# Attention on one NeuronCore: the relative term of the six widest steps made for 256 columns and added on VectorE

## The chip, the cores and the metric

The kernel runs on one core of one Trainium2 chip. The metric is the device time of one execution in microseconds (us). The five engines of the core work in order, each on its own queue, and meet at semaphores: TensorE (PE, with its weight loads as PEld), VectorE (DVE), ScalarE (ACT), GpSimd (POOL) and SyncE (SP), which issues the DMAs.

## The reference, cut to what matters

A hybrid block on x of 4 x 512 x 128: attention with relative positions, a mixture layer, a state-space mixer, a mixture layer again. Only the attention is touched:

```python
qx, kx, vx = split_head(x @ Wq.T), split_head(x @ Wk.T), split_head(x @ Wv.T)   # 16 heads of 8
ns = jnp.arange(n) + (MAXLEN - n)                  # n = 512, MAXLEN = 256: the first half is negative
ex = rel_embed[ns].reshape(n, NH, HD).transpose(1, 0, 2)
srel = srel_skew(jnp.einsum('bhnd,hmd->bhnm', qx, ex))
qk = (jnp.einsum('bhnd,bhmd->bhnm', qx, kx) + srel) * inv_dim
atten = jax.nn.softmax(qk - mask, axis=-1)         # causal mask
out = jnp.einsum('bhnm,bhmd->bhnd', atten, vx)
```

Negative indices wrap, so the relative embedding repeats with a period of 256 positions: the relative term of a query for the key 256 positions earlier is the same number.

## The kernel before, in words

`project` makes queries, keys and values. `attend` is the stage in question. `mix` is all that follows. In `attend` the 16 heads run two to a pass (eight passes, `PASSES`), one after the other, and a head is 16 steps (`TILES`). Step n of a head takes 32 queries of all 4 batches, which fill 128 partitions, against the first 32(n+1) keys, so the width grows from 32 to 512 columns. A step goes through these stations:

- PE `scores`: the relative term as fp32 matmuls (L601, four column groups of 32, two instructions each), the products of queries and keys as bf16 matmuls into the same bank (L607), the causal mask on the last 32 columns (L611). There are four score banks.
- DVE `row_max` (L526): the negated maximum of the row, read from PSUM.
- ACT `probabilities` (L567): exp(score - maximum), PSUM to SBUF (`pr`).
- PE `turn` (L621): transposes of `pr`, one for each 128 keys, into one of two banks; DVE copies out the even steps (L532), ACT the odd ones (L573).
- PE `values` (L635), once in four steps: the turned probabilities times the values, into the head's output bank (two such banks, one for each head of a pass).
- At the end of a head: DVE `out_copy` (L536), PE `turn_out` (L642), DVE `finish` (L541, L544).

Each engine runs a list of steps written out by hand (`step`), with fixed lags. On PE a pair of steps is: scores of an even step, scores of the odd one, then `values` of the step four back (PV = 4) if it ends a row, then the turns of the two steps before the pair (TURN = 2), then `turn_out` six back. A score bank is free when the exponential of the step four back is done. The lists are the same for all heads; the first steps stand ahead of a loop and the last pass behind it. SP loads the next pass's operands of a head once that head's scores are done, and POOL spreads its queries (L499); both run far ahead of their use.

Of the kernel before, what the change touches and what calls it, by code (L numbers as in the profile page):

```python
# [20 lines left out]
P = 128  # L21
# [12 lines left out]
HP = 2  # L34
# [141 lines left out]
class AttentionBuffers:  # L176

    def __init__(self, nc, sem, mem):
        def tmp(name, shape, dt=fp32):
            return mem.enter_context(nc.sbuf_tensor(name, shape, dt))  # L180
        self.v_all = tmp("v_all", [P, NB * NT, D])
        self.msel, self.mneg = tmp("msel", [P, P], bf16), tmp("mneg", [P, TQ], bf16)
        self.rel = [tmp(f"rel{i}", [P, EEW]) for i in range(HP)]
        self.qr = [tmp(f"qr{i}", [P, NB, N]) for i in range(HP)]
        self.qd = [tmp(f"qd{i}", [P, N // QB, NB * QB]) for i in range(HP)]
        self.ks = [tmp(f"ks{i}", [2 * KROWS, 2, N], bf16) for i in range(HP)]
        self.qs = [tmp(f"qs{i}", [2 * KROWS, 2, 2 * N], bf16) for i in range(HP)]
# [5 lines left out]
        self.negm = tmp("negm", [P, HP * TILES])  # L193
# [214 lines left out]
def attend(nc, sem, bank, cst, ident, relx, v_all, o_all, q_parts, k_parts, q_late, a, x_all, w, w_ok):  # L408
# [17 lines left out]
    negm, ot, rec, q_in = a.negm, a.ot, a.rec, a.q_in  # L426

    ready = [sem(f"b_head_in{i}") for i in range(HP)]
    qd_ok, vh_ok = sem("b_queries"), sem("b_values")
# [1 line left out]
    tr_ok = sem("b_turned")  # L431
    ev = [sem("b_turned_copied_by_vector"), sem("b_turned_copied_by_scalar")]
    pv_ok = sem("b_out")
    ot_ok, ott_ok, rec_ok, o_ok = sem("b_out_copied"), sem("b_out_turned"), sem("b_recip"), sem("b_out_done")

    S_BANKS, T_BANKS = 4, 2
    s_bank, t_bank, o_banks = bank[0:S_BANKS], bank[S_BANKS:S_BANKS + T_BANKS], bank[6:6 + HP]
    assert STEPS % S_BANKS == STEPS % T_BANKS == 0

    def where(m):  # L440
# [35 lines left out]
    with nc.Block() as block:  # L476
# [41 lines left out]
        def _(dve):  # L518

            for i in range(HP):  # L520
                nc.vector.memset(ot[i][:, :], 0.0).then_inc(o_ok, 1)

            def row_max(it, m):
                n = m % TILES
                dve.wait_ge(s_ok, it * STEPS + m + 1)
                nc.vector.tensor_reduce(negm[:, m % STEPS:m % STEPS + 1], s_bank[m % S_BANKS][:, 0:(n + 1) * TQ], AX.X, ALU.max,  # L526
                                        negate=True).then_inc(max_ok, 1)
# [5 lines left out]

            def out_copy(it, h):
                dve.wait_ge(pv_ok, it * HP * NT + (h + 1) * NT)
                nc.vector.tensor_copy(ot[h % HP][:, :], o_banks[h % HP][:, :]).then_inc(ot_ok, 1)  # L536

            def finish(it, h):
                dve.wait_ge(ott_ok, it * HP + h + 1)
                turned = o_banks[h % HP][:, :].rearrange("p (t b v) -> p t b v", t=NT, b=NB)  # L540
# [22 lines left out]
        def _(act):  # L563
            def probabilities(it, m):
                n = m % TILES
                act.wait_ge(max_ok, it * STEPS + m + 1)
                nc.scalar.activation(pr[n][:, 0:(n + 1) * TQ], s_bank[m % S_BANKS][:, 0:(n + 1) * TQ], ACT.Exp,  # L567
                                     bias=negm[:, m % STEPS:m % STEPS + 1]).then_inc(p_ok, 1)

            def turned_copy(it, m):  # L570
# [2 lines left out]
                nc.scalar.activation(pt[t][:, :, r, :], t_bank[m % T_BANKS][:, 0:(t + 1) * P].rearrange("p (j m) -> p j m", m=P),  # L573
                                     ACT.Copy).then_inc(ev[1], 1)

            def step(it, m):
# [6 lines left out]

        @block.tensor
        def _(pe):
            def scores(it, m):
                i, n, t, r = where(m)
                w = (n + 1) * TQ
                s = s_bank[m % S_BANKS]
                if n == 0:  # L590
                    pe.wait_ge(ready[i], (it + m // STEPS) * 16 * LOADS + 16 * (LOADS - 1))
                    pe.wait_ge(qd_ok, it * 2 * HP + m // TILES * 2 + 1)
                if n == FIRST * QB // TQ:
                    pe.wait_ge(qd_ok, it * 2 * HP + m // TILES * 2 + 2)
                if m >= S_BANKS:
                    pe.wait_ge(p_ok, it * STEPS + m - S_BANKS + 1)
                for k in range(2):
                    first = n * TQ + k * QB
                    for c in range(2):
                        row = 64 * k + 32 * c  # L600
                        nc.tensor.matmul(s[row:row + 32, 0:w], qd[i][:, first // QB, 32 * c:32 * c + 32],  # L601
                                         rel[i][:, N - first:N - first + w], start=True, stop=False, skip_group_check=True)
                for k in range(2):
                    first = n * TQ + k * QB
                    for c in range(2):
                        row = 64 * k + 32 * c
                        nc.tensor.matmul(s[row:row + 32, 0:w], qs[i][:, c, 2 * first:2 * first + 2 * QB], ks[i][:, c, 0:w],  # L607
                                         start=False, stop=False, skip_group_check=True)
# [15 lines left out]
            def values(it, m):  # L624

                i, n, t, r = where(m)
                if t == 0:
                    pe.wait_ge(vh_ok, it * HP + m // TILES + 1)
                    pe.wait_ge(o_ok, it * HP + m // TILES + 1)
                for k in (m - 1, m):  # L630
                    pe.wait_ge(ev[k % 2], it * STEPS // 2 + k // 2 + 1)
                for j in range(t + 1):
                    keys = pt[t][:, j, :, :].rearrange("p r (k b a) -> p (r k) b a", b=NB, a=QB)
                    for b in range(NB):
                        last = nc.tensor.matmul(o_banks[i][VW * b:VW * b + VW, t * P:(t + 1) * P], vh[i][:, b * NT + j, :],  # L635
                                                keys[:, :, place(b), :], start=(j == 0), stop=(j == t), skip_group_check=True)
                last.then_inc(pv_ok, 1)

            def turn_out(it, h):
                pe.wait_ge(ot_ok, it * HP + h + 1)  # L640
                for t in range(NT):
                    last = nc.tensor.transpose(o_banks[h % HP][:, t * P:(t + 1) * P], ot[h % HP][:, t * P:(t + 1) * P], ident)  # L642
                last.then_inc(ott_ok, 1)

            def step(it, m):
                if due(it, m):
                    scores(it, m)
                if m % 2 == 0:
                    return
                if due(it, m - PV) and ends_row(m - PV):  # L650
                    values(it, m - PV)
                for k in (m - TURN - 1, m - TURN):
# [1089 lines left out]
```

## Time and profile before

| | us |
|---|---|
| three runs | 675.52, 670.81, 672.01 (median 672.01) |
| the profiled execution | 670.72 |
| its span | 668.8 |
| attention, first score matmul to the last instruction of `finish` | 53.4 to 370.2 |
| busy in the span: PE, DVE, ACT, POOL | 567.6, 434.5, 327.6, 193.4 |

Busy PE time is a union of matmuls whose ends are modelled: a matmul's duration includes its way through the array, while the next one already streams. What a matmul costs the PE is therefore read from the start of one group to the start of the next. Behind the attention lie some 300 us of other stages that the change does not touch.

### The profile page before, as it was taken

What the parts mean: (1) busy time and instruction counts of PE and PEld (TensorE: products, weight loads), DVE (VectorE), ACT (ScalarE), POOL (GpSimd) and SP (SyncE); (2) the same over time, 40 slices, a digit from 0 to 9 for tenths busy, and PEclk for the clock granted to TensorE, in tenths of its full rate; (3) what the DMA queues carried; (4) which work ended last, traced back from release to release, by engine and by line L of the source; (5) the groups of instructions that cost most, each with busy time, mean ns of one, the idle gap of its engine ahead of it and who ended that gap; (6) DMA issues with size and microseconds to landing.
All of it is one profiled execution on the core that took longest, in us unless ns stands there. A gap on an engine that the chain in (4) does not pass through costs nothing. (4 is left out here: it accounts for less than half of the span.)

```text
span 668.8 us, 21773 instructions
## 1 busy us (share of the span) xinstructions
PE 567.6 (85%) x8300; PEld 361.0 (54%) x8300; DVE 434.5 (65%) x1241; ACT 327.6 (49%) x689; POOL 193.4 (29%) x165
## 2 busy tenths in 40 slices
PE   4608899999999999999999596958959869879786
PEld 2305566666666666666665554635646436456562
DVE  6524555666666665666665557857975796869767
ACT  2514455555555555555554422755732425567433
POOL 4025202222221222322200413005832331038412
PEclk9858999999999999999999887888997996979969
DMA  8972432244444323444400211110000100010001
GB/s 214 271 218 70 117 82 85 71 108 115 114 108 99 88 71 93 115 115 110 104 19 1 61 54 53 53 28 13 3 1 0 36 2 0 16 22 3 2 0 33
DMA packets 39957, 46.28 MB, mean 69 GB/s; under 512 B 6976, under 2 KB 31600, under 8 KB 39904
## 3 DMA queue, kind: packets, MB, share of 16 engines
q1 hardware_dynamic: 39904, 45.57, 25.5%
q8 instruction: 33, 0.54, 0.3%
q14 instruction: 20, 0.16, 0.1%
HBM read 38.35 MB, written 7.21 MB: 68 GB/s over the span
## 5 line engine op out<-in xcount | busy, mean ns | idle before, releaser
L567 ACT ACTIVATE pr<-psum,negm 128x32 f32<-128x32 f32 (+15 forms) x256 | 122.0, 487 | 128.1 <-DVE negm L526 125.2
L601 PE MATMUL psum<-rel,qd 128*32 128x32 f32 (+15 forms) x2048 | 163.3, 404 | 19.4 <-DMA qs<-q_parts 19.4
L526 DVE TENSOR_REDUCE negm<-psum 128x1 f32<-128x32 f32 (+15 forms) x256 | 111.5, 441 | 92.1 <-PE psum L611 86.8
L499 POOL TENSOR_TENSOR qd<-qr,cst 128x512 f32<-128x512 f32 (+1 forms) x32 | 76.2, 2381 | 243.4 <-PE psum L635 183.6
L621 PE MATMUL psum<-cst,pr 128*128 128x128 f32 x640 | 98.6, 285 | 0.5 <-DVE pt L532 0.4
L621 PEld LDWEIGHTS psum<-cst,pr 128*128 128x128 f32 x640 | 68.0, 141 | 21.1 <-issue 12.7
L532 DVE COPY pt<-psum 128x128 f32<-128x128 f32 (+3 forms) x128 | 62.2, 486 | 24.0 <-PE psum L621 23.8
L607 PE MATMUL psum<-ks,qs 96*32 96x32 bf16 (+15 forms) x1024 | 77.3, 284 | 0.0
L573 ACT ACTIVATE pt<-psum 128x128 f32<-128x128 f32 (+3 forms) x128 | 55.5, 433 | 27.3 <-PE psum L621 26.3
L1468 PE MATMUL psum<-ex_sb,c_xnT 128*128 128x512 f32 x128 | 61.7, 632 | 3.4 <-DVE res L1015 3.4
L601 PEld LDWEIGHTS psum<-rel,qd 128*32 128x32 f32 x2048 | 40.6, 111 | 44.2 <-DMA qs<-q_parts 19.6
L1015 DVE SCALAR_TENSOR_TENSOR res<-psum,onehot,res 128x128 f32<-128x128 f32 x192 | 51.8, 342 | 10.1 <-PE psum L1468 5.8
L635 PE MATMUL psum<-pt,vh 128*32 128x128 f32 x1280 | 47.2, 274 | 4.3 <-issue 2.0
L611 PE MATMUL psum<-mneg,msel 128*32 128x32 bf16 x1024 | 50.9, 180 | 0.0
L611 PEld LDWEIGHTS psum<-mneg,msel 128*32 128x32 bf16 x1024 | 30.7, 100 | 32.3 <-issue 26.5
L607 PEld LDWEIGHTS psum<-ks,qs 96*32 96x32 bf16 x1024 | 30.3, 98 | 29.8 <-issue 23.0
L890 POOL TENSOR_TENSOR lm<-lm,gm 128x1024 f32<-128x1024 f32 x16 | 37.7, 2358 | 27.0 <-ACT lm L1358 27.0
L1468 PEld LDWEIGHTS psum<-ex_sb,c_xnT 128*128 128x128 f32 x128 | 25.3, 206 | 34.0 <-issue 23.9
L635 PEld LDWEIGHTS psum<-pt,vh 128*32 128x32 f32 x1280 | 31.7, 110 | 8.7 <-issue 5.3
L1282 ACT ACTIVATE weighed<-psum,onehot 128x128 f32<-128x128 f32 x64 | 17.4, 382 | 29.9 <-DVE onehot L999 16.0
L1039 DVE SCALAR_TENSOR_TENSOR xbc<-psum,cw_sb,xbc 128x511 f32<-128x511 f32 (+2 forms) x36 | 26.7, 746 | 3.8 <-ACT xbc L1315 2.9
L881 POOL TENSOR_TENSOR c_turned<-xd,dec 128x256 f32<-128x256 f32 x16 | 10.1, 629 | 63.3 <-ACT dec L1348 63.3
(178 smaller groups left out, 791.3 us busy)
## 6 DMA issues: line engine op xcount, KB each, us to landing
qr<-q_late SPq DMA_DIRECT2D x16, 768.0 KB, 6.7
rel<-in_relx SPq DMA_DIRECT2D x16, 272.0 KB, 5.8
qr<-q_late SPq DMA_DIRECT2D x16, 256.0 KB, 4.1
q_parts<-qpt SPq DMA_DIRECT2D x12, 256.0 KB, 4.0
qs<-q_parts SPq DMA_DIRECT2D x16, 192.0 KB
cum_l<-in_head_sel SPq DMA_DIRECT2D x8, 376.0 KB
qs<-q_parts SPq DMA_DIRECT2D x16, 128.0 KB
k_parts<-kpt SPq DMA_DIRECT2D x12, 128.0 KB, 4.2
```

The lines of the kernel that those rows point to most:

```text
L499: nc.gpsimd.tensor_tensor(qd[i][:, blocks, :].rearrange("p k (b a) -> p b k a", a=QB), qr[i][:, :, :].rearrange("p b (k a) -> p b k a", a= ...
L526: nc.vector.tensor_reduce(negm[:, m % STEPS:m % STEPS + 1], s_bank[m % S_BANKS][:, 0:(n + 1) * TQ], AX.X, ALU.max, negate=True).then_inc(m ...
L532: nc.vector.tensor_copy(pt[t][:, :, r, :], t_bank[m % T_BANKS][:, 0:(t + 1) * P].rearrange("p (j m) -> p j m", m=P)).then_inc(ev[0], 1)
L567: nc.scalar.activation(pr[n][:, 0:(n + 1) * TQ], s_bank[m % S_BANKS][:, 0:(n + 1) * TQ], ACT.Exp, bias=negm[:, m % STEPS:m % STEPS + 1]).t ...
L573: nc.scalar.activation(pt[t][:, :, r, :], t_bank[m % T_BANKS][:, 0:(t + 1) * P].rearrange("p (j m) -> p j m", m=P), ACT.Copy).then_inc(ev[ ...
L601: nc.tensor.matmul(s[row:row + 32, 0:w], qd[i][:, first // QB, 32 * c:32 * c + 32], rel[i][:, N - first:N - first + w], start=True, stop=F ...
L607: nc.tensor.matmul(s[row:row + 32, 0:w], qs[i][:, c, 2 * first:2 * first + 2 * QB], ks[i][:, c, 0:w], start=False, stop=False, skip_group_ ...
L611: last = nc.tensor.matmul(s[32 * c:32 * c + 32, w - TQ:w], a.msel[:, 32 * c:32 * c + 32], a.mneg[:, :], start=False, stop=True, skip_group ...
L621: last = nc.tensor.transpose(t_bank[m % T_BANKS][:, j * P:(j + 1) * P], pr[n][:, j * P:(j + 1) * P], ident)
L635: last = nc.tensor.matmul(o_banks[i][VW * b:VW * b + VW, t * P:(t + 1) * P], vh[i][:, b * NT + j, :], keys[:, :, place(b), :], start=(j == ...
L1015: nc.vector.scalar_tensor_tensor(out=res[:, n, :], in0=bank[2 + u % EX_BANKS][:, e * D:(e + 1) * D], scalar=onehot[:, n, k * E // 2 + e:k ...
L1468: nc.tensor.matmul(bank[2 + u % EX_BANKS], tile(n), w.ex[:, 4 * k:4 * k + 4, :].rearrange("p e d -> p (e d)"), start=True, stop=True).then ...
```

## The change

The six widest steps of a head (n = 10 to 15, `WIDE` = 10) no longer build the relative term in the score bank. PE makes it for 256 columns only, for both steps of a pair, into one bank (`r_bank`). ACT copies that bank to SBUF (`rr`, a ring of four). DVE adds it to the products and takes the maximum in one kind of instruction (`tensor_tensor_reduce`, with a negated sum and a minimum): first for the keys beyond the last 288, with the last of the 256 columns once more (the period), then for the last 288 with the first minimum as its start value. The sum is written to `pr`, and the exponential reads it there. The last 32 columns get their relative term from PE as before. Before and after the first passes stands a one-element memset, and the second pass waits for the first on DVE's own semaphore.

The order changes too: PE makes the scores of a pair as one block, wide pairs with both relative terms first; ACT's exponentials lag one pair (EXP = 2), the turns two pairs (TURN = 4), `values` 6, `turn_out` 8; on DVE the second half of a wide odd step comes behind the copy of a turned step; a score bank of a wide step is free when DVE is through with it; one output bank serves both heads.

```diff
-    TURN, PV, TURN_OUT = 2, 4, 6
+    EXP, TURN, PV, TURN_OUT = 2, 4, 6, 8
...
+            for r in range(4):
+                nc.gpsimd.memset(rr[:, r, MAXLEN:], 0.0).then_inc(tail_ok, 1)
...
+            def wide_max(it, m):
+                pair = (m, m + 1)
+                dve.wait_ge(s_ok, it * STEPS + m + 2)
+                dve.wait_ge(rc_ok, wide_pairs(it, m))
+                nc.vector.memset(gap[:, 0:1], 0.0)
+                for k in pair:
+                    n, w = k % TILES, (k % TILES + 1) * TQ
+                    nc.vector.tensor_tensor_reduce(out=pr[n][:, 0:w - SPAN], in0=s_bank[k % S_BANKS][:, 0:w - SPAN],
+                                                   in1=rr[:, k % R_RING, MAXLEN - (w - SPAN):MAXLEN], scale=-1.0, scalar=float(-NEG * 10),
+                                                   op0=ALU.add, op1=ALU.min, accum_out=negl[:, k % STEPS:k % STEPS + 1]).then_inc(first_ok, 1)
+                dve.wait_ge(first_ok, 2 * wide_pairs(it, m))
+                nc.vector.memset(gap[:, 1:2], 0.0)
+
+            def last_max(it, k):
+                n, w = k % TILES, (k % TILES + 1) * TQ
+                nc.vector.tensor_tensor_reduce(out=pr[n][:, w - SPAN:w], in0=s_bank[k % S_BANKS][:, w - SPAN:w],
+                                               in1=rr[:, k % R_RING, :], scale=-1.0, scalar=negl[:, k % STEPS:k % STEPS + 1],
+                                               op0=ALU.add, op1=ALU.min, accum_out=negm[:, k % STEPS:k % STEPS + 1]).then_inc(max_ok, 1)
...
             def step(it, m):
-                if due(it, m):
+                early = m % 2 and m % TILES >= WIDE
+                if due(it, m) and not early:
                     row_max(it, m)
                 if m % 2:
...
                     if due(it, m - TURN - 1):
                         turned_copy(it, m - TURN - 1)
+                    if due(it, m) and early:
+                        row_max(it, m)
...
+            def relative_copy(it, m):
+                act.wait_ge(r_ok, wide_pairs(it, m))
...
+                nc.scalar.activation(rr[:, m % R_RING:m % R_RING + 2, 0:MAXLEN], r_bank[:, :].rearrange("p (r w) -> p r w", r=2), ACT.Copy).then_inc(rc_ok, 1)
+
             def step(it, m):
-                if due(it, m):
-                    probabilities(it, m)
+                if m % 2 == 0 and m % TILES >= WIDE and due(it, m):
+                    relative_copy(it, m)
+                if due(it, m - EXP):
+                    probabilities(it, m - EXP)
                 if m % 2 and due(it, m - TURN):
                     turned_copy(it, m - TURN)
...
+            def scores(it, pair):
+                wide = pair[0] % TILES >= WIDE
+                if wide:
+                    for m in pair:
+                        relative(it, m)
+                for m in pair:
+                    enter(it, m)
+                    if not wide:
+                        relative(it, m)
+                    products(it, m)
```

`enter` holds the waits ahead of a score bank, `relative` the L601 matmuls (256 columns into `r_bank` in wide steps), `products` those of L607, the 32-column relative term of a wide step, and L611.

## Rows read from the trace of the kernel before

**Rows 1.** Busy time by stretch: stretch, length, busy us (x instructions) by engine, granted clock, DMA.

```profile
150.00:250.00 100.00, 99.49 (x1984) 64.29 (x1976) 61.89 (x156) 55.32 (x125) 25.03 (x15) 1.00 0.38 98
```

**Rows 2.** Timeline of all engines: start us, length, engine, line, operation, [idle before].

```profile
207.22 1.04 PE L601 MATMUL psum<-rel,qd 128*32 128x512 f32 x8
...
208.08 0.40 PE L607 MATMUL psum<-ks,qs 96*32 96x512 bf16 x4
...
208.30 0.20 PE L611 MATMUL psum<-mneg,msel 128*32 128x32 bf16 x4
...
208.33 0.84 PE L635 MATMUL psum<-pt,vh 128*32 128x128 f32 x24
208.56 0.69 DVE L526 TENSOR_REDUCE negm<-psum 128x1 f32<-128x512 f32 x1 [0.45 <-PE psum L611]
...
209.10 1.09 PE L621 MATMUL psum<-cst,pr 128*128 128x128 f32 x8
...
209.80 0.69 DVE L532 COPY pt<-psum 128x512 f32<-128x512 f32 x1 [0.55 <-PE psum L621]
...
210.13 0.27 PE L601 MATMUL psum<-rel,qd 128*32 128x32 f32 x8
...
210.21 0.20 PE L607 MATMUL psum<-ks,qs 96*32 96x32 bf16 x4
...
210.41 0.20 PE L611 MATMUL psum<-mneg,msel 128*32 128x32 bf16 x4
...
210.55 1.09 PE L621 MATMUL psum<-cst,pr 128*128 128x128 f32 x8
...
211.68 0.60 ACT L573 ACTIVATE pt<-psum 128x512 f32<-128x512 f32 x1 [0.40 <-PE psum L621]
...
212.12 0.20 PE L611 MATMUL psum<-mneg,msel 128*32 128x32 bf16 x4
...
212.42 1.08 PE L635 MATMUL psum<-pt,vh 128*32 128x128 f32 x32
```

**Rows 3.** Groups of VectorE instructions by line and shape: busy us, mean ns of one.

```profile
L532 DVE COPY pt<-psum 128x384 f32<-128x384 f32 x32 | 17.7, 552 | 5.6 <-PE psum L621 5.6
L1157 DVE TENSOR_TENSOR st<-sm,psum 128x256 f32<-128x256 f32 x24 | 10.1, 421 | 0.8
L1039 DVE SCALAR_TENSOR_TENSOR xbc<-psum,cw_sb,xbc 128x510 f32<-128x510 f32 x12 | 9.0, 749 | 0.4
L1015 DVE SCALAR_TENSOR_TENSOR res<-psum,onehot,res 128x128 f32<-128x128 f32 x192 | 51.8, 342 | 10.1 <-PE psum L1468 5.8 <-POOL res L868 3.9 <-DVE onehot L999 0.2
L972 DVE MEMSET c_spare<- 1x1 f32 x8 | 0.5, 59 | 0.0
```

**Rows 4.** Timeline of VectorE in a later stage: six of L1015 in a row.

```profile
539.88 1.64 DVE L1015 SCALAR_TENSOR_TENSOR res<-psum,onehot,res 128x128 f32<-128x128 f32 x6
```

**Rows 5.** Groups of ScalarE instructions by line and shape.

```profile
L573 ACT ACTIVATE pt<-psum 128x384 f32<-128x384 f32 x32 | 15.6, 486 | 1.0
L567 ACT ACTIVATE pr<-psum,negm 128x448 f32<-128x448 f32 x16 | 10.2, 634 | 6.4 <-DVE negm L526 6.4
```

**Rows 6.** Timeline of the end of the attention.

```profile
362.72 0.20 PE L611 MATMUL psum<-mneg,msel 128*32 128x32 bf16 x4
...
364.22 0.69 DVE L532 COPY pt<-psum 128x512 f32<-128x512 f32 x1 [0.55 <-PE psum L621]
...
365.06 1.06 PE L621 MATMUL psum<-cst,pr 128*128 128x128 f32 x8 [0.44 <-DVE pt L532]
...
369.48 0.26 DVE L541 RECIPROCAL rec<-psum 128x16 f32<-128x16 f32 x1 [0.75 <-PE psum L642]
369.77 0.48 DVE L544 TENSOR_TENSOR o_all<-psum,rec 128x32 f32<-128x32 f32 x4
```

**Rows 7.** Busy time by stretch around the one long idle stretch of TensorE.

```profile
78.00:80.00 2.00, 0.04 (x4) 0.07 (x6) 0.44 (x2) 0.82 (x2) 2.00 (x1) 1.00 0.33 123
80.00:84.00 4.00, 4.00 (x45) 1.95 (x45) 0.88 (x2) 0.88 (x2) 1.11 (x2) 0.57 0.14 55
```

More of the change, by code:

```diff
@@ L192, in __init__ @@
         self.pt = [tmp(f"pt{t}", [P, t + 1, PER, P]) for t in range(NT)]
-        self.negm = tmp("negm", [P, HP * TILES])
+        self.rr = tmp("rr", [P, 4, MAXLEN + TQ])
+        self.negm, self.negl = tmp("negm", [P, HP * TILES]), tmp("negl", [P, HP * TILES])
+        self.gap = tmp("gap", [1, 2])
         self.ot = [tmp(f"ot{i}", [P, N]) for i in range(HP)]
@@ L425, in attend @@
     rel, qr, qd, ks, qs, vh, pr, pt = a.rel, a.qr, a.qd, a.ks, a.qs, a.vh, a.pr, a.pt
-    negm, ot, rec, q_in = a.negm, a.ot, a.rec, a.q_in
+    rr, gap, negm, negl, ot, rec, q_in = a.rr, a.gap, a.negm, a.negl, a.ot, a.rec, a.q_in
     ready = [sem(f"b_head_in{i}") for i in range(HP)]
@@ L433, in attend, with wide_pairs @@
     pv_ok = sem("b_out")
+    tail_ok = sem("b_no_relative_for_own_keys")
+    first_ok, r_ok, rc_ok = sem("b_max_of_first_keys"), sem("b_relative"), sem("b_relative_copied")
     ot_ok, ott_ok, rec_ok, o_ok = sem("b_out_copied"), sem("b_out_turned"), sem("b_recip"), sem("b_out_done")
     S_BANKS, T_BANKS = 4, 2
-    s_bank, t_bank, o_banks = bank[0:S_BANKS], bank[S_BANKS:S_BANKS + T_BANKS], bank[6:6 + HP]
+    s_bank, t_bank, r_bank, o_bank = bank[0:S_BANKS], bank[S_BANKS:S_BANKS + T_BANKS], bank[6], bank[7]
+    WIDE = MAXLEN // TQ + 2
+    SPAN = MAXLEN + TQ
+    WIDES = TILES - WIDE
+    R_RING = 4
+    def wide_pairs(it, m):
+        return (it * HP + m // TILES) * (WIDES // 2) + (m % TILES - WIDE) // 2 + 1
     assert STEPS % S_BANKS == STEPS % T_BANKS == 0
@@ L566, in probabilities @@
                 act.wait_ge(max_ok, it * STEPS + m + 1)
+                if n >= WIDE:
+                    nc.scalar.activation(pr[n][:, 0:(n + 1) * TQ], pr[n][:, 0:(n + 1) * TQ], ACT.Exp,
+                                         bias=negm[:, m % STEPS:m % STEPS + 1], scale=-1.0).then_inc(p_ok, 1)
+                    return
                 nc.scalar.activation(pr[n][:, 0:(n + 1) * TQ], s_bank[m % S_BANKS][:, 0:(n + 1) * TQ], ACT.Exp,
@@ L585, in _, with enter @@
         def _(pe):
-            def scores(it, m):
+            def enter(it, m):
                 i, n, t, r = where(m)
-                w = (n + 1) * TQ
-                s = s_bank[m % S_BANKS]
                 if n == 0:
@@ L595, in scores, with relative @@
                 if m >= S_BANKS:
-                    pe.wait_ge(p_ok, it * STEPS + m - S_BANKS + 1)
+                    freed = max_ok if (m - S_BANKS) % TILES >= WIDE else p_ok
+                    pe.wait_ge(freed, it * STEPS + m - S_BANKS + 1)
+            def relative(it, m):
+                i, n, t, r = where(m)
+                if n >= WIDE and m % 2 == 0 and wide_pairs(0, m) > 1:
+                    pe.wait_ge(rc_ok, wide_pairs(it, m) - 1)
+                w = (n + 1) * TQ
+                lo, hi = (w - SPAN, w - TQ) if n >= WIDE else (0, w)
+                to = r_bank[:, m % 2 * MAXLEN:(m % 2 + 1) * MAXLEN] if n >= WIDE else s_bank[m % S_BANKS]
                 for k in range(2):
@@ L600, in scores, with products @@
                         row = 64 * k + 32 * c
-                        nc.tensor.matmul(s[row:row + 32, 0:w], qd[i][:, first // QB, 32 * c:32 * c + 32],
-                                         rel[i][:, N - first:N - first + w], start=True, stop=False, skip_group_check=True)
+                        last = nc.tensor.matmul(to[row:row + 32, 0:hi - lo], qd[i][:, first // QB, 32 * c:32 * c + 32],
+                                                rel[i][:, N - first + lo:N - first + hi], start=True, stop=n >= WIDE, skip_group_check=True)
+                if n >= WIDE and m % 2:
+                    last.then_inc(r_ok, 1)
+            def products(it, m):
+                i, n, t, r = where(m)
+                w = (n + 1) * TQ
+                s = s_bank[m % S_BANKS]
                 for k in range(2):
@@ L607, in scores @@
                         nc.tensor.matmul(s[row:row + 32, 0:w], qs[i][:, c, 2 * first:2 * first + 2 * QB], ks[i][:, c, 0:w],
-                                         start=False, stop=False, skip_group_check=True)
+                                         start=n >= WIDE, stop=False, skip_group_check=True)
+                if n >= WIDE:
+                    for k in range(2):
+                        first = n * TQ + k * QB
+                        for c in range(2):
+                            row = 64 * k + 32 * c
+                            nc.tensor.matmul(s[row:row + 32, w - TQ:w], qd[i][:, first // QB, 32 * c:32 * c + 32],
+                                             rel[i][:, N - first + w - TQ:N - first + w], start=False, stop=False, skip_group_check=True)
                 for c in range(4):
@@ L634, in values @@
                     for b in range(NB):
-                        last = nc.tensor.matmul(o_banks[i][VW * b:VW * b + VW, t * P:(t + 1) * P], vh[i][:, b * NT + j, :],
+                        last = nc.tensor.matmul(o_bank[VW * b:VW * b + VW, t * P:(t + 1) * P], vh[i][:, b * NT + j, :],
                                                 keys[:, :, place(b), :], start=(j == 0), stop=(j == t), skip_group_check=True)
@@ L641, in turn_out @@
                 for t in range(NT):
-                    last = nc.tensor.transpose(o_banks[h % HP][:, t * P:(t + 1) * P], ot[h % HP][:, t * P:(t + 1) * P], ident)
+                    last = nc.tensor.transpose(o_bank[:, t * P:(t + 1) * P], ot[h % HP][:, t * P:(t + 1) * P], ident)
                 last.then_inc(ott_ok, 1)
             def step(it, m):
-                if due(it, m):
-                    scores(it, m)
                 if m % 2 == 0:
                     return
+                if due(it, m):
+                    scores(it, (m - 1, m))
                 if due(it, m - PV) and ends_row(m - PV):
```

14 lines of the change are left out of this document (11 added, 3 removed).

## The prediction

> **What bounds the kernel now.** The busy times by stretch come first: in the middle of the attention PE is busy 99.49 of 100 us at full clock (1.00), DVE 61.89 and ACT 55.32 [rows 1]. The reader is to see one engine without gaps and two that wait for it, so a microsecond taken off PE is a microsecond gained, as long as no other queue then holds PE up. The timeline of one head comes next, since starts give what each group costs PE and which engine answers how late. The groups by shape give what DVE and ACT pay for an instruction; the end of the attention shows what PE loses when it does wait.
>
> **What PE saves.** The relative term of 512 columns lasts from 207.22 to 208.08, 0.86 us, that of 32 columns from 210.13 to 210.21, 0.08 [rows 2]: 1.625 ns a column. A wide step of width w now makes 256 columns and, apart, 32: it saves 1.625 ns x (w - 256) and pays 0.08 more. The widths 352 to 512 exceed 256 by 1056 columns in all: 1.72 - 6 x 0.08 = **1.24 us a head**. The extra 32-column group is bounded by 0.05 (32 columns streaming only) and 0.16 (twice the row, should its eight weight loads not hide): 1.42 to 0.76.
>
> One present wait goes: the last row's `values` could start 0.03 after the mask (208.30 to 208.33), at 212.15, but starts at 212.42, when ACT's copy of step 15 (211.68 + 0.60) has landed: 0.27 lost [rows 2]. With `values` a pair later, the scores between are those of steps 4 and 5, 128 columns more than those of 2 and 3, at some 2.0 ns a column (relative term and product) 0.26 us: the copy is just in time. I take **0.26** off; bounds 0 and 0.27.
>
> **What is added, and who covers it.** The three ACT copies a head of 512 columns, some 0.60 each [rows 2], and the DVE work lie on engines with a third of their time free [rows 1], so as a sum they cost nothing; what counts is what stands behind them in the queue. The narrow steps of the next head are short on PE while DVE still works on the widest pair, so I walk through pair (14,15). N is the start of the mask of step 15.
>
> - PE: turns start N + 0.14 (210.41 to 210.55); six transposes of steps 10 and 11, at six eighths of 209.10 to 210.13, take 0.77; scores of steps 0 and 1 take 0.28 to their mask (210.13 to 210.41), then 0.03 [rows 2]. At **N + 1.22** PE wants `values` of step 11, and behind it the turn of step 12, which both need DVE's copy of step 10.
> - DVE starts at N + 0.26 (208.30 to 208.56) [rows 2]. In its queue: a memset, the first passes of 192 and 224 columns, a wait for itself, a memset, the last pass of step 14 over 288 columns, and only then that copy. A plain two-input pass of 256 columns takes 0.421; with a per-partition scalar 128 take 0.342 and 510 take 0.749, 1.065 ns a column [rows 3]. So the first passes are 0.353 and 0.387, the last one 0.512, the copy 0.552, a memset 0.06 [rows 3]. Neighbours without a wait overlap by (6 x 0.342 - 1.64) / 5 = 0.08 [rows 4]; a wait for oneself costs 0.03 (369.48 + 0.26 to 369.77) [rows 6]. The trace has no instruction that also gives out an accumulated value; I bound its readout by 0 and by 0.15, what a 256-column pass takes beyond its columns, and take 0.06, the memset, which also writes one element and reads no tensor. Sum: 0.06 + 0.353 + 0.387 - 0.08 + 0.12 + 0.03 + 0.06 + 0.512 + 0.06 + 0.552 - 0.08 = 1.97. The copy ends at N + 2.23; PE moves 0.15 after a copy (364.91 to 365.06) [rows 6], at **N + 2.38**.
> - ACT must also have copied step 11. Its copy of the relative term ends near N + 0.22 (two terms of 0.44, 0.23 to be seen, 0.60, against 1.50 from the first relative matmul to N). Two exponentials at 0.634, taken alike, and a copy at 0.486 [rows 5], less two overlaps of 0.08, plus 0.05 for exponentials that read SBUF (an estimate): N + 1.87, seen at N + 2.0. So DVE comes last, but ACT is 0.4 behind it.
>
> PE therefore waits 2.38 - 1.22 = **1.16 us a head**, at a place where it does not wait now; bounds 0.98 and 1.43 from the readout. At pairs (10,11) and (12,13) the same walk leaves DVE's copy 0.1 to 0.4 ahead of PE, as the next pair's scores are wide: no wait. Score banks, the single output bank (needed again three pairs after `turn_out` is issued, against about 1 us of `finish`) and the bank of the relative term are free in time by the same walk. POOL's four small memsets run while it waits for its first DMA. Loads start on the same event as before, and their queues have a head's time.
>
> **Sum.** A head: -1.24 - 0.26 + 1.16 = -0.34. Up to the first N: -1.24 and six transposes that now come later, -0.77: -2.0. Fifteen heads from N to N: -5.1. The end, now 7.53 from 362.72 to 370.25 [rows 6]: after, N + 2.38, `values` 0.77 (208.33 to 209.10), copy of step 12 begun 0.70 after its turns (209.10 to 209.80) and lasting 0.69 [rows 2], 0.15, then as now 5.19 from the last turns (365.06): 9.88, +2.35. Total -4.8: 670.72 - 4.8 = **665.9, say 666 us**. The profiled execution stands 1.3 below the median shown; the three runs spread wider than that, so I leave it.
>
> The Trainium skill, page "VectorE: DVE Perf Modes", section "Two Vector instructions with no wait between them", counts an op that also writes out its accumulator as two instructions. That agrees with a readout above 0, which no run here shows.
>
> **Rivals.**
> - *The wait is shorter* (0.15). If memset, readout and overlaps are all cheaper, ACT's N + 2.0 decides: wait 0.8, -0.7 a head, -10.6: 660. Without any wait: -1.5 a head, 646. For it: the small DVE terms are stacked up here, and the shortest ones are the least known. Against: the copy stands behind three passes in an in-order queue, 1.25 us by rows alone.
> - *The fused pass streams at half rate* (0.15), slower. DVE then needs 1.065 ns more for each of 2592 columns, 2.8 us a head. At (14,15) it is 0.75 more ahead of the copy; DVE falls behind at the pairs before as well, with waits of about 0.4 and 0.3 there and 2.4 at step 0: +1.6 a head, 697. It decides from about 1.2 times the price of a column taken here: the gain of 4.8 is 0.3 a head. For it: no row has such an instruction. Against: two-input passes with one input in PSUM run at 1.065 ns [rows 3].
> - *The clock falls in the new wait* (0.08), slower. From 78 to 80 PE idles, 0.04 us busy and the clock still at 1.00; over the next 4.00 us it is 0.57, a mean of the levels of 2.4 and 1.2 GHz, 4.00 x 0.43 = 1.7 us lost [rows 7]. Once a head, that gives 670.7 - 4.8 + 16 x 1.7 = 693. Against: the new gap is about half as long.
> - *The change gains nothing on PE* (0.07): if the 32-column groups and the waits between groups cost 0.16 and more, and the 0.26 stays: 676.
>
> The Trainium skill, "Vector Engine (DVE) Microarchitecture Reference", section "Points that are easy to get wrong", says that a scalar-tensor-tensor instruction with two non-bf16 SBUF sources halves its throughput, for want of a port for the accumulator. Here one source lies in PSUM, so the rule need not bind; if it does, the second rival follows.
>
> **How the numbers follow.** My forecast has 0.55; its own range, with tail group, readout and the old wait at their ends, is 660 to 676. A measurement here can tell about 1% (6.7 us) from no change. Faster by over 1%, below 664: the first rival and somewhat under half of the forecast's range, 0.40. Within 1%: the rest of it and most of the last rival, 0.36. Slower: 0.24. From 652 to 690 the range leaves out the no-wait end and the far end of the two slow rivals.
>
> **What would show it.** Starts of PE groups: 0.44 and 0.08 for a relative term of a wide step. A PE idle time of about 1.2 a head ahead of `values` of the third row, ended by the copy of a turned step on DVE (if by ACT: the first rival). Fused passes of 0.35 to 0.52 us, their readout apart or inside. Granted clock 1.00 through the stage. The forecast is wrong if PE waits at a second place in each head, or if fused passes cost much more than plain ones.

## The result and the profile after

The changed kernel takes 725.94 us (median; 719.77 to 727.07) against 673.57 us for the kernel before in the same comparison: a ratio of **1.0762, 95% interval 1.0686 to 1.0838**. It is slower by some 50 us, where 666 us and a range of 652 to 690 had been forecast. The profiled execution took 725.65 us, with a span of 723.5 us against 668.8 before.

Two lines of the page say most of it, here of the kernel before and then of the changed one. The first gives busy time, share and instructions of each engine, the second the packets of the queue that brings instructions, their megabytes, and the time they took as a share of 16 DMA engines' span.

```profile
PE 567.6 (85%) x8300; PEld 361.0 (54%) x8300; DVE 434.5 (65%) x1241; ACT 327.6 (49%) x689; POOL 193.4 (29%) x165
...
q8 instruction: 33, 0.54, 0.3%
```

```profile
PE 566.1 (78%) x9068; PEld 378.5 (52%) x9068; DVE 449.4 (62%) x1625; ACT 343.1 (47%) x737; POOL 192.7 (27%) x169
...
q8 instruction: 87, 1.43, 0.9%
```

TensorE is busy for as long as before, although the change takes work off it: a lower clock takes back what is saved (the written-out run below does the same work in 543.4 us). The loss itself is idle time, 157.4 us against 101.2. Nor did DVE become the bound. The second line is the unusual one: 87 packets where there were 33. TensorE's waits in the attention (what it waited for: us in total, times, longest) name the idle time:

```profile
PE psum L663 <- issue: 27.2, 12, 2.9
...
PE psum L722 <- issue: 15.5, 7, 2.8
PE psum L722 <- DVE pt L572: 13.1, 16, 1.2
...
PE psum L687 <- issue: 1.0, 1, 1.0
```

The wait for DVE's copy, once a head, was forecast. The 43.7 us of "issue" were not: there TensorE waited for nothing that a semaphore shows. Before, that view had one such idle time, of 2.0 us. Starts in the timeline place them, here in one pass:

```profile
200.21 0.69 PE L663 MATMUL psum<-rel,qd 128*32 128x288 f32 x8 [2.56 <-issue]
...
203.59 0.75 PE L663 MATMUL psum<-rel,qd 128*32 128x320 f32 x2 [2.00 <-issue]
...
223.94 0.41 PE L722 MATMUL psum<-pt,vh 128*32 128x128 f32 x3 [2.28 <-issue]
```

Three a pass, at the same instructions in pass after pass (152.04, 155.41 and 176.20 in the pass before). Stretches of that pass (length, busy us and instructions of PE, PEld, DVE, ACT, POOL, granted clock, DMA share, GB/s) give the price:

```profile
188.68:236.42 47.74, 39.31 (x873) 27.19 (x871) 25.73 (x110) 23.13 (x55) 9.86 (x6) 0.93 0.31 83
200.20:203.50 3.30, 1.38 (x20) 0.56 (x21) 0.46 (x1) 0.00 (x0) 0.14 (x1) 0.79 0.10 35
203.60:206.50 2.90, 2.90 (x24) 1.60 (x23) 0.72 (x2) 0.00 (x0) 0.00 (x0) 0.50 0.02 6
206.50:209.50 3.00, 3.00 (x52) 1.77 (x52) 0.23 (x2) 1.29 (x4) 0.00 (x0) 0.60 0.00 0
```

A pass lasts 47.74 us (38.6 before). Of these 6.84 are the three idle times, and behind one the clock stands at 0.50, the level of 1.2 GHz, for 2.90 us of work without a gap, and at 0.60 over the next 3.00. Over the pass it is 0.93: at most 47.74 x 0.07 = 3.3 us, as a part of it falls into an idle time. Together some 10 us a pass.

The groups of VectorE's new instructions (busy us, mean ns of one, idle before):

```profile
L554 DVE CUSTOM_DVE_ANT_0 pr<-psum,rr,negl 128x288 f32<-128x288 f32 x96 | 49.0, 511 | 2.1
L546 DVE DVE_READ_ACCUMULATOR2_ANT negl<- 128x1 f32 x96 | 8.0, 83 | 0.0
L546 DVE CUSTOM_DVE_ANT_0 pr<-psum,rr 128x224 f32<-128x224 f32 x16 | 6.2, 387 | 0.0
L546 DVE CUSTOM_DVE_ANT_0 pr<-psum,rr 128x192 f32<-128x192 f32 x16 | 5.7, 358 | 0.0
```

They cost what was forecast (0.512, 0.387 and 0.353 us, from [rows 3]). The readout is an instruction of its own; in the timeline the next pass starts together with it. And the timeline at the pair (14,15), where the walk of the prediction was made:

```profile
214.01 0.20 PE L687 MATMUL psum<-mneg,msel 128*32 128x32 bf16 x4
...
214.41 0.06 DVE L543 MEMSET gap<- 1x1 f32 x1 [0.78 <-ACT rr L627]
...
215.23 0.20 PE L687 MATMUL psum<-mneg,msel 128*32 128x32 bf16 x4
...
215.62 0.55 DVE L572 COPY pt<-psum 128x384 f32<-128x384 f32 x1
...
216.23 0.86 PE L722 MATMUL psum<-pt,vh 128*32 128x128 f32 x24 [0.79 <-DVE pt L572]
```

N is 214.01. The last narrow mask (215.23) has PE ready at N + 1.25; DVE's copy ends at N + 2.16, and PE goes on at N + 2.22.

### The profile page after: what moved, and what is told of

The parts are those of the page before. It is cut to its first block and busy times, and to the rows that moved or that the text cites. A ratio compares the mean times of both kernels' runs of the same rounds, so it can differ in the third digit from the quotient of the medians.

```text
span 723.5 us, 23903 instructions
## 1 busy us (share of the span) xinstructions
PE 566.1 (78%) x9068; PEld 378.5 (52%) x9068; DVE 449.4 (62%) x1625; ACT 343.1 (47%) x737; POOL 192.7 (27%) x169
## 5 line engine op out<-in xcount | busy, mean ns | idle before, releaser
L663 PE MATMUL psum<-rel,qd 128*32 128x256 f32 (+9 forms) x2048 | 139.2, 364 | 46.5 <-issue 27.2
L708 PE MATMUL psum<-cst,pr 128*128 128x128 f32 x640 | 101.7, 291 | 0.4 <-DVE pt L572 0.4
L566 DVE TENSOR_REDUCE negm<-psum 128x1 f32<-128x32 f32 (+9 forms) x160 | 53.1, 340 | 69.5 <-PE psum L687 62.5
L663 PEld LDWEIGHTS psum<-rel,qd 128*32 128x32 f32 x2048 | 47.6, 113 | 82.7 <-issue 55.7
L722 PE MATMUL psum<-pt,vh 128*32 128x128 f32 x1280 | 56.0, 281 | 29.3 <-issue 15.5
L614 ACT ACTIVATE pr<-psum,negm 128x32 f32<-128x32 f32 (+9 forms) x160 | 56.1, 405 | 13.6 <-DVE negm L566 12.9
L611 ACT ACTIVATE pr<-pr,negm 128x352 f32<-128x352 f32 (+2 forms) x96 | 59.1, 649 | 3.3 <-DVE negm L554 3.3
L722 PEld LDWEIGHTS psum<-pt,vh 128*32 128x32 f32 x1280 | 34.7, 111 | 35.8 <-issue 19.1
L554 DVE CUSTOM_DVE_ANT_0 pr<-psum,rr,negl 128x288 f32<-128x288 f32 x96 | 49.0, 511 | 2.1
L627 ACT ACTIVATE rr<-psum 128x512 f32<-128x512 f32 x48 | 28.7, 597 | 30.8 <-PE psum L663 29.8
```

The source lines that it names most:

```text
L611: nc.scalar.activation(pr[n][:, 0:(n + 1) * TQ], pr[n][:, 0:(n + 1) * TQ], ACT.Exp, bias=negm[:, m % STEPS:m % STEPS + 1], scale=-1.0).the ...
L663: last = nc.tensor.matmul(to[row:row + 32, 0:hi - lo], qd[i][:, first // QB, 32 * c:32 * c + 32], rel[i][:, N - first + lo:N - first + hi] ...
L708: last = nc.tensor.transpose(t_bank[m % T_BANKS][:, j * P:(j + 1) * P], pr[n][:, j * P:(j + 1) * P], ident)
L722: last = nc.tensor.matmul(o_bank[VW * b:VW * b + VW, t * P:(t + 1) * P], vh[i][:, b * NT + j, :], keys[:, :, place(b), :], start=(j == 0), ...
```

## The experiments

**The theory** after the first look: TensorE's instructions for one pass no longer stay on the core. The tail groups add 48 matmuls and 48 weight loads a head, so a pass of the loop is 1712 matmul and weight load instructions where it was 1520, and about a hundred others either way, for registers, semaphores and the branch. (By the trace the attention has 6080 matmuls in eight passes before and 6848 after, each with a weight load. The expectations below give 1536, 1728, 1632 and 1512, which is 16 too many in each; the differences are right.) After each jump back they are fetched again; TensorE waits for them, and the clock falls. **The rival:** the idle times belong to something else of the change, its order of work, its waits or the relative term's ring. The experiments ask in turn for the loop's length, its jump, its place, and the parts of the change.

### Is it the length of the loop?

**Before, made longer** (1712 a pass). Nothing of the change is in it; the mask matmuls of six steps are made three times over.

```
-                for c in range(4):
+                for c in range(4 + 8 * (n >= 10)):      # c % 4 as the column group
```

> The kernel before, nothing of the change, with the mask matmuls of the six widest steps made three times (they only make masked scores more negative): 1728 TensorE instructions a pass, as the changed kernel has. The added matmuls themselves stream 16 x 48 times 32 columns, 0.01 to 0.03 us each, 10 to 23 us. Theory (instruction list too long): idle times by issue two or three times a pass, 80 to 95 instruction packets, 720 to 745 us. Rival (order and waits of the change): no such idle times, 33 packets, 680 to 695 us.

Measured: 713.17 us, ratio 1.0654 (1.0587 to 1.072), under the range of the theory and far above the rival's. Its instruction queue and its wait:

```profile
q8 instruction: 87, 1.43, 0.9%
...
PE psum L601 <- issue: 30.8, 6, 5.2
```

The same 87 packets, and one idle time of some 5 us in each of the six passes that follow a jump back. (Eight passes run; the loop holds seven, so it jumps back six times.) PE's busy time grows by 14 us (581.5 against 567.6), for the added matmuls and for the clock (0.94 between 100 and 330 us, against 1.00) together; the idle times make up most of the rest. Relative term, fused passes and order are not needed for the slowdown.

**Before, half as much longer** (1616 a pass): the same with `range(4 + 4 * (n >= 10))`.

> The kernel before with the mask matmuls of the six widest steps made twice: 1632 TensorE instructions a pass, as the changed kernel with the mask in the ring has. Theory: the same side of the limit as that run, 676 to 684 us without or 710 to 730 us with idle times by issue. Rival: 676 to 684 us.

Measured: 730.88 us in its one run, so without an interval; 86 packets; 42 us of "issue" in 16 idle times, where the version above has 31 in six. It is shorter and yet idle for longer: length alone doesn't set the price.

**After, shorter by the mask** (1616 a pass). The mask of the wide steps is put once into the own-key columns of the ring that ACT's copies leave alone, and their mask matmuls go.

```
+            dve.wait_ge(mask_ok, 1)
+            for r in range(4):
+                nc.vector.tensor_copy(rr[:, r, MAXLEN:], r_bank[:, 0:TQ]).then_inc(tail_ok, 1)
...
+                    last.then_inc(s_ok, 1)      # on the tail's last matmul of a wide step
+                    return
```

> The changed kernel with the mask of the six widest steps in the ring's tail, the narrow steps' mask as it is: 1632 TensorE instructions a pass. Theory: if the limit lies above this, as the previous run, 655 to 668 us with about 33 instruction packets; if it lies between 1536 and 1632, idle times by issue and 700 to 720 us. Rival (order and waits): about 720 us whatever the count.

Measured: 711.87 us in the run that was profiled and 724.3 in another; 87 packets and 43.4 us of "issue", so the loop is still fetched in every pass.

**After, shorter than before** (1496 a pass): in addition the four 32-column mask matmuls of a narrow step become one over all 128 rows.

```
-                for c in range(4):
-                    last = nc.tensor.matmul(s[32 * c:32 * c + 32, w - TQ:w], a.msel[:, 32 * c:32 * c + 32], a.mneg[:, :], ...)
+                last = nc.tensor.matmul(s[:, w - TQ:w], a.msel[:, :], a.mneg[:, :], ...)
```

> The changed kernel with a shorter instruction list on TensorE and the same work: in the six widest steps the causal mask stands in the tail of the ring from which VectorE adds, so their four mask matmuls go; in the ten narrow steps the four 32-column mask matmuls are one of 128. One pass of the loop (two heads) has 1512 TensorE instructions (matmuls and weight loads) where the kernel before has 1536 and the changed one 1728. Theory (TensorE's instructions of one pass no longer stay on the core between passes and are fetched anew, so TensorE stands idle for 2 to 3 us three times a pass): the idle times put down to issue disappear, instruction packets on the instruction queue fall from 87 back to about 33, a pass takes some 37 to 38 us, time 655 to 668 us. Rival (the idle times come from the new order and its new semaphore waits, and only show as issue): they stay, time about 720 us.

Measured: 676.14 us (675.07 to 677.89), ratio 1.0107 (1.0057 to 1.0157); 33 packets, no "issue" left in the stage, clock 1.00. The fetching is gone, as the theory says; the time is not the one expected, and the timeline of a narrow step shows why:

```profile
193.60 0.19 PE L695 MATMUL psum<-mneg,msel 128*128 128x32 bf16 x1
193.64 1.07 PE L715 MATMUL psum<-cst,pr 128*128 128x128 f32 x8
...
200.04 0.31 PE L683 MATMUL psum<-ks,qs 96*32 96x288 bf16 x4
200.28 0.19 PE L695 MATMUL psum<-mneg,msel 128*128 128x32 bf16 x1
200.40 0.75 PE L670 MATMUL psum<-rel,qd 128*32 128x320 f32 x8
```

From the products' start to the next step's start are 0.24 + 0.12 us. In after these are 0.13 and 0.03 (200.71, 200.84, 200.87 in its timeline). The one wide matmul loses some 0.2 us where groups of 32 columns follow it, and next to nothing where the turns follow, which use 128 columns too (193.60 to 193.64). Six steps of a head pay it in full, 1.2 us; two more stand ahead of the wait for DVE, which shrinks from 0.79 to 0.45. That is the difference between the head of 19.77 us here and the 18.59 us of the written-out run below. Making one matmul of four was the experiment's own mistake.

### Is it the jump back?

**After, with TensorE's passes written out** (still 1712 a pass, but no jump). Only TensorE's program is changed; the other engines keep their loops.

```
-        with engine.Fori(0, PASSES - 1) as it:
+        if engine.engine == nc.tensor.engine:
+            for it in range(PASSES - 1):
+                for m in range(LAG, LAG + STEPS):
+                    step(it, m)
+        else:
+            ...
```

> The changed kernel with TensorE's loop over the passes written out, so that its instructions are read once in a row and never jumped back to; the other engines keep their loops. Theory a (it is the jump back to instructions no longer held that costs the idle times): they go, 664 to 680 us, with 85 to 90 instruction packets read ahead in time. Theory b (reading 1728 instructions a pass takes longer than the pass lets it, jump or not): idle times by issue stay, 710 us or more.

Measured: 660.73 us (659.42 to 662.05), ratio 0.9897 (0.9821 to 0.9974), a little under the range of theory a; theory b is out. Busy times, queue and waits, and two stretches (one head, and most of the stage):

```profile
PE 543.4 (82%) x9068; PEld 368.8 (56%) x9068; DVE 447.9 (68%) x1625; ACT 342.7 (52%) x737; POOL 193.1 (29%) x169
...
q8 instruction: 74, 1.21, 0.8%
...
PE psum L727 <- DVE pt L577: 13.1, 16, 1.2
...
PE psum L668 <- issue: 3.6, 4, 1.6
...
PE psum L734 <- issue: 0.9, 1, 0.9
...
183.63:202.22 18.59, 17.80 (x444) 12.90 (x443) 12.82 (x56) 11.50 (x28) 4.96 (x3) 1.00 0.40 106
145.00:330.00 185.00, 172.82 (x4116) 124.88 (x4119) 123.53 (x515) 110.48 (x260) 49.59 (x30) 1.00 0.41 106
```

All its instructions come over the queue once, 74 packets, and yet "issue" falls from 43.7 to 4.5 us: what is fetched in a straight line comes mostly in time, what is fetched after a jump does not. The same matmuls and weight loads in the same order then run 65 us faster (725.94 to 660.73). Two undisturbed heads take 37.18 us against 47.74, 10.56 less, which the 6.84 of idle time and up to 3.3 of clock nearly account for. Not all heads are undisturbed here: seven of fifteen are longer by 0.5 to 1.9 us, the 4.5 of "issue" among the reasons. From the third row's `values` in the first pass to the same place six passes later, the changed kernel takes 288.2 us (71.35 to 359.59) and this one 231.5 (69.39 to 300.88): 56.8 of the 63.6 by which the spans differ. It settles a second thing: the wait for DVE is there in each head as before, and the granted clock stays at 1.00. The clock of the changed kernel fell behind the fetches, not behind the new wait.

### Is it the place of the loop?

**Before, with its loop moved by 64 instructions.** Ahead of everything in the attention, TensorE makes 32 matmuls into a bank that is overwritten later. The loop is the kernel's before, 1520 a pass.

```
+            for k in range(32):
+                nc.tensor.matmul(bank[6][0:32, 0:TQ], a.msel[:, 0:32], a.mneg[:, :], start=True, stop=True, ...)
```

> The kernel before, nothing of the change, with 32 idle 32-column matmuls on TensorE ahead of all steps, so that its loop starts 64 instructions later, where that of the order alone starts. Theory: about 60 instruction packets, idle times of 3 to 4 us by issue in every second pass, 690 to 710 us. Rival (the place does not matter): 33 packets, 667 to 671 us.

Measured: 710.06 us (707.0 to 713.11), ratio 1.0576 (1.0489 to 1.0663). Queue, wait, and one idle time in the timeline:

```profile
q8 instruction: 60, 0.98, 0.6%
...
PE psum L604 <- issue: 29.1, 10, 5.5
...
143.52 0.97 PE L604 MATMUL psum<-rel,qd 128*32 128x224 f32 x8 [5.48 <-issue]
```

The big ones stand at 143.52, 234.65 and 326.26, in every second pass. With nothing of the change, 64 instructions ahead of the loop cost 39 us. A loop of one and the same length is held at one place in the program (33 packets) and not at another (60).

**After with 256 columns in all** (1520 a pass, as before). The relative term of a wide step is its last 256 columns, the own keys' included, and the tail groups go; `rel` is laid out periodic for that.

```
-    SPAN = MAXLEN + TQ
+    SPAN = MAXLEN
...
-                lo, hi = (w - SPAN, w - TQ) if n >= WIDE else (0, w)
+                lo, hi = (w - SPAN, w) if n >= WIDE else (0, w)
-                if n >= WIDE:                   # the 32-column tail, eight matmuls
-                    ...
```

> The change with 256 columns taken as the last 256 of the row, own keys included, so that the six widest steps need no separate 32-column relative term: the list of relative embeddings is laid out with its period past its end, and the mask stays where it was. One pass has 1536 TensorE instructions, as the kernel before. Theory (the change's loss is the instruction list, and its saving on TensorE is real): no idle times by issue, 33 instruction packets, a head in 17.7 to 18.1 us instead of 19.3, one idle time of 0.5 to 0.9 a head ahead of the third row's values, time 645 to 655 us. Rival (fused passes on VectorE and the new order cost about what TensorE saves, so that the run with the mask in the ring and 1512 instructions, 676, was not slow from its wide mask matmuls): 664 to 676 us.

Measured: 684.11 us (681.9 to 685.58), ratio 1.0255 (1.0193 to 1.0317). Neither theory nor rival had this number. 60 packets, and the big idle times again in every second pass (its timeline):

```profile
137.91 1.19 PE L658 MATMUL psum<-rel,qd 128*32 128x288 f32 x8 [3.73 <-issue]
...
220.32 0.69 PE L658 MATMUL psum<-rel,qd 128*32 128x288 f32 x8 [3.79 <-issue]
...
303.49 1.19 PE L658 MATMUL psum<-rel,qd 128*32 128x288 f32 x8 [3.44 <-issue]
```

This miss led to the loop's place as a question of its own, and to the shifts.

**The same, moved** by 48 such matmuls (96 instructions).

> The run with the last 256 columns, and 48 idle 32-column matmuls on TensorE ahead of all steps, while it waits for its first DMA: they move the loop by 96 instructions and change nothing else. Theory (what the core holds counts in blocks of instructions, and a loop that starts late in a block needs one block more, so that the same 1536 instructions a pass are held in one place and fetched again in another): instruction packets fall from 60 to about 34, no idle times by issue, 650 to 660 us. Rival (the number of instructions, or the change's order, decides, wherever the loop starts): 60 packets and 680 to 686 us as before.

Measured: 655.39 us (653.96 to 658.8), ratio **0.9771 (0.9711 to 0.983)**: faster than both kernels. Queue and one head:

```profile
q8 instruction: 32, 0.52, 0.3%
...
202.54:220.81 18.27, 17.46 (x395) 12.32 (x394) 12.56 (x55) 11.54 (x28) 4.96 (x3) 1.00 0.41 105
```

32 packets; only two "issue" idle times are left, both before 100 us. Some 29 us are gained by 48 matmuls that compute nothing.

### What the parts of the change do by themselves

**The order alone** (1520 a pass): exponentials one pair late, transposes two, the single output bank, but no wide steps, so scores and maxima as before.

```
-    WIDE = MAXLEN // TQ + 2
+    WIDE = TILES
```

> The change's order alone: no step counts as wide, so the relative term is made whole on TensorE as before, while scores come in pairs, exponentials lag one pair, turns two pairs, and one output bank serves both heads. 1536 TensorE instructions a pass. Theory: the 0.27 us wait a head at the last row's values goes, the end grows by about 1: 664 to 668 us where the kernel before takes 669. Rival (the longer lags and the one output bank cost time by themselves): 674 us or more.

Measured: 704.48 us (699.24 to 706.83), ratio 1.0546 (1.0464 to 1.0629), with 60 packets. Fetches cover it up, so it was **run again, moved** by the same 48 matmuls.

> The change's order alone, and the same 48 idle matmuls. Theory: 34 packets, no idle times by issue, and then the order itself is worth about 0.27 us a head less its longer end: 664 to 669 us where the kernel before takes 669. Rival (order decides): about 700 us.

Measured: 676.57 us (670.46 to 680.33), ratio 1.0083 (1.0043 to 1.0124); 33 packets, heads of 19.47 to 19.49 us against 19.30. The packets are as the theory has them; the time is not, it lies 7.6 us above the range. The wait ahead of the last row's `values` is gone, but the timeline has another ahead of the third row's:

```profile
208.29 0.49 ACT L620 ACTIVATE pt<-psum 128x384 f32<-128x384 f32 x1 [1.56 <-PE psum L711]
...
208.47 0.20 PE L690 MATMUL psum<-mneg,msel 128*32 128x32 bf16 x4
...
208.93 0.86 PE L725 MATMUL psum<-pt,vh 128*32 128x128 f32 x24 [0.25 <-ACT pt L620]
```

PE is ready 0.03 after the mask, at 208.50, and goes on at 208.93: 0.43 lost, where 0.27 was lost at the old place [rows 2]. Now only the shortest scores stand between the turn of step 11 and its `values`.

**The turned copy first.** In the version with 256 columns, DVE's last passes of a wide pair are put behind the copy that `values` wait for, without and with the shift.

```
+                    else:
+                        last_max(it, m - 1)
+                        last_max(it, m)
```

> As the run with the last 256 columns, but on VectorE the last pass of the even step comes behind the copy of the turned step, next to the last pass of the odd step. Theory (TensorE waits at the third row's values for a copy that stands behind a pass of 0.5 us): the idle time falls by 0.3 to 0.5 a head, 4 to 8 us less than that run. Rival (ScalarE's copy or the later maximum of the even step takes its place): within 2 us of it.

> The run with the copy ahead of the last pass of the even step, and the same 48 idle matmuls. Theory: 3 to 7 us less than the previous run, 645 to 656 us, with the idle time ahead of the third row's values at 0.6 a head instead of 0.85. Rival: 678 to 684 us.

Measured: 681.72 us (ratio 1.0214, 1.015 to 1.0278; 60 packets), and with the shift 656.32 us (0.9765, 0.9713 to 0.9817; 32 packets). Steady heads are 18.04 us against 18.26, so 0.22 a head is gained: TensorE's wait falls from 0.81 to 0.58, where ACT's copy of step 11 and DVE's end together. Over 16 heads that should be 3.5 us, but there are 2.4 us more of "issue" near the start, and the two medians can't be told apart. The idle time came out as the theory of the second run has it (0.58, where 0.6 was expected); no gain in time is shown, and the 4 to 8 us and 3 to 7 us expected are not there.

## Why the prediction was wrong

**The step that failed** is the one beneath the sum: "one engine without gaps", whose time is made of what its instructions stream and of semaphores. It took for granted that TensorE always has its next instructions. The change adds 192 instructions to a loop of 1520, and no line of the sum, no bound and no rival asked where they come from. The "issue" idle time of 2.0 us near 80 us in [rows 7] was in hand and read only for the clock that fell behind it. One glance at the instruction queue's packets would have posed the question, though not answered it: only the shifted kernel showed how near the old loop was to the edge.

**What the fetch costs.** Changed kernel against the one with TensorE's passes written out: 723.5 - 659.9 = 63.6 us of span. Of these 43.7 - 4.5 = 39.2 are idle time by "issue", and 566.1 - 543.4 = 22.7 are longer busy time of TensorE for the same matmuls, at the lower clock (0.899 against 0.927 over the span). Nine packets are added for each pass that is fetched again: 54 = 6 x 9 in the changed kernel, 27 = 3 x 9 where every second pass was.

The Trainium skill, page "Runtime: NRT & Kernel Launch", section "Instruction fetch mechanics", says that a taken branch to a target outside the window of two pages that is held at the time has to wait for a fetch. The written-out run, which has no such branch, agrees as to the wait (43.7 to 4.5 us of "issue"). That section of the Trainium skill gives TensorE 2048 instructions, refilled by 256. As an estimate from these figures, a pass of some 1620 instructions touches seven or eight blocks, by where it begins, and one of some 1810 at least eight, so that seven held and eight not would fit every count above. No run here shows the blocks themselves. As to the window of two pages, the measurement decides against that section of the Trainium skill for this loop: 1520 matmuls and weight loads are more than two blocks of 256, and they repeated with 33 packets in all.

**The other steps,** read where the fetch is out of the way:

- *PE saves 1.24 us a head.* 256 columns last 0.44 us as forecast, a tail group 0.06 instead of 0.08: 1.72 - 6 x 0.06 = 1.36.
- *The old wait of 0.26 goes.* It does (no such wait in the moved run of the order), but that order alone loses 0.43 in its place with ACT's copy. In the full change the later DVE copy takes that very place, so only the larger of the two is paid.
- *The new wait of 1.16.* Its place and releaser were right. By starts it is 2.22 - 1.25 = 0.97, just under the lower bound. DVE began at N + 0.40, not 0.26, as ACT's copy of the relative term came last; but readouts overlapped the next pass, and PE followed the copy by 0.06, not 0.15.
- *A head: -0.34.* Written out, undisturbed heads are 18.59 us where they were 19.30: -0.71, against -1.36 - 0.27 + 0.97 = -0.66 by the measured terms.
- *Sum -4.8.* The attention of the written-out run goes from 52.16 to 364.18 us, 312.0 against 316.8 before: -4.8, as forecast, but by luck. Eight of the fifteen heads from N to N gain twice the forecast; the other seven take 19.1 to 20.5 us, and the first twelve together last 231.5, as long as twelve undisturbed heads of the kernel before (111.86 to 343.39). What is gained is 2.1 in the last three heads, and 3.8 because the kernel before has its own idle time near 80 us, with the clock behind it, in its first heads; 1.2 are lost ahead of the first `values` of a third row. The last head ends 9.73 after N (9.88 forecast). The span is 8.9 us shorter than before, so 1.3 us of it lie ahead of the attention and 2.8 behind it, where nothing was changed; these are not explained, and it is luck too that 660.73 lies near the 666 forecast.

**The rivals.** The shorter wait came nearest in the gain of an undisturbed head (-0.7 forecast, -0.71 measured), but its wait was to be 0.8, ended by ACT, and it was 0.97, ended by DVE; its 660 against the 660.73 written out is luck. Half rate: no, 288 columns took 511 ns. (The rule of the Trainium skill, page "Vector Engine (DVE) Microarchitecture Reference", section "Points that are easy to get wrong", on two SBUF sources does not bind here, with one source in PSUM. That an op which writes out its accumulator is two instructions, as the Trainium skill has it on page "VectorE: DVE Perf Modes", section "Two Vector instructions with no wait between them", agrees with the trace, at 83 ns for the second.) The clock in the new wait: no, 1.00 through 145 to 330 us of the written-out run. Nothing gained on PE: no. None of the four looked at TensorE's instructions.

**What stays open:** why a loop that is only just too long is fetched in every second pass rather than in each; why 1616 instructions a pass cost more than 1712 in the lengthened kernel before; why one pass has three shorter idle times and another a single one of 5 us; and why the first pass, ahead of any jump back, has an idle time of 2.0 us in the kernel before and of 2.26 in the changed one (at 79.04), while the written-out run has no more than 0.44 there. The changed kernel itself was not moved, so whether any place would hold its 1712 is not shown. The place of the fetched parts among the instructions would be the natural guess, but was not varied by itself.

## What to carry to other kernels

Before lengthening the body of a loop, count the instructions that each engine issues in one pass, and look at the instruction queue's packets: if they grow by a fixed number a pass, the body is being fetched again, and a few instructions more or fewer, or the same ones elsewhere, can outweigh the whole edit. An idle time put down to "issue" on the bounding engine is a question to be asked before the sum, and writing that one engine's passes out, or moving its loop, is a cheap way to answer it. A comparison of two loop orders is only worth reading when neither fetches: here the order alone came out at +5.5% and, moved, at +0.8%.

## What the runs showed of the hardware

- A TensorE loop of 1520 matmul and weight load instructions a pass was held or not held by its place alone: 33 packets and 668.8 us of span, or, 64 instructions later, 60 packets and 711.3 us.
- An idle time for instructions is mostly 1 to 5.5 us. The clock stood at 0.50 for 2.90 us behind one of 2.00 that followed 3.4 us after one of 2.56; behind one of 2.28 by itself it stayed at 1.00 (223.94 to 226.94), behind one of 2.0 in the kernel before it did not [rows 7], and why is open. A wait of 0.8 to 1.0 us in each head left it at 1.00.
- A fused add and maximum with one source in PSUM and one in SBUF took 358 ns for 192 columns and 387 for 224, near a plain two-input pass by its columns; its readout is an instruction of 83 ns that lies beside the next pass.
- One mask matmul across 128 rows between groups of 32 columns cost some 0.2 us more a step than four small ones.
